# A linear attention stage in a software pipeline, and stack loads moved in a twelve-stage transformer kernel

**Profile.** How to read it: one execution, slowest core, us unless ns; L and a number is a source line. 1 busy time by engine, 2 the same in 40 slices (tenths; PEclk the granted TensorE clock), 3 DMA queues, 4 the chain that set the end, 5 groups by cost and what they waited for, 6 DMA issues and landing times. The chain is left out here.

```text
span 1551.8 us, 25894 instructions
## 1 busy us (share of the span) xinstructions
PE 1230.3 (79%) x9175; PEld 751.7 (48%) x9217; DVE 921.5 (59%) x2394; ACT 691.7 (45%) x1300; POOL 252.3 (16%) x525
## 2 busy tenths in 40 slices
PE   4786998686497497556999999999957669869993
PEld 2332334585243297344666666666646623323332
DVE  6539873433577454665676666766742265487746
ACT  2553874131452021101667675666623425526663
POOL 2211111353000254100000000000006512111110
PEclk8877999798798599765999999999977869979995
DMA  5424220394702476000000000000026641041100
GB/s 140 123 87 132 53 101 11 110 295 152 180 2 88 143 240 218 3 0 1 1 1 1 1 2 1 1 1 1 1 66 207 195 112 43 3 130 41 42 7 14
DMA packets 85599, 114.54 MB, mean 74 GB/s; under 512 B 11281, under 2 KB 65758, under 8 KB 85198
## 3 DMA queue, kind: packets, MB, share of 16 engines
q1 hardware_dynamic: 81026, 103.78, 22.7%
q0 software_dynamic: 4448, 9.12, 2.0%
HBM read 85.79 MB, written 26.61 MB: 72 GB/s over the span
## 5 line engine op out<-in xcount | busy, mean ns | idle before, releaser
L662 DVE TENSOR_REDUCE mx<-ps 128x4 f32<-128x1024 f32 (+1 forms) x128 | 153.6, 1222 | 69.8 <-PE ps L599 61.4
L805 PE MATMUL ps<-probs,vaug 128*32 128x256 f32 (+1 forms) x1792 | 146.3, 401 | 13.8 <-ACT probs L773 9.4
L2204 DVE CUSTOM_DVE_ANT_0 wring<-ps,probs 128x768 f32<-128x768 f32 x128 | 122.6, 958 | 57.2 <-PE ps L2076 56.8
L2160 ACT COPY qs<-ps 128x768 f32<-128x768 f32 x128 | 102.4, 801 | 97.7 <-PE ps L2083 97.7
L763 ACT ACTIVATE probs<-ps 128x1024 f32<-128x1024 f32 x96 | 98.3, 1024 | 85.6 <-PE ps L637 85.6
L768 ACT ACTIVATE probs<-ps 128x512 f32<-128x512 f32 x192 | 106.2, 594 | 54.5 <-PE ps L725 52.6
L2142 ACT ACTIVATE wring<-wring,r 128x768 f32<-128x768 f32 x128 | 120.7, 943 | 2.9 <-DVE r L2207 2.9
L236 POOL TENSOR_TENSOR rstd<-veps,mhalf 128x8 f32<-128x8 f32 x14 | 23.2, 1657 | 592.7 <-DVE veps L221 565.4
L599 PE MATMUL ps<-ks,qs 49*128 49x256 bf16 (+1 forms) x512 | 85.5, 376 | 40.4 <-DVE mx L657 11.6
L2083 PE MATMUL ps<-ident,wring 128*128 128x128 f32 x768 | 110.4, 281 | 3.2 <-DVE wring L2241 3.2
L2083 PEld LDWEIGHTS ps<-ident,wring 128*128 128x128 f32 x768 | 84.6, 141 | 39.6 <-issue 35.4
(11 more groups left out here) (311 smaller groups left out, 2350.1 us busy)
## 6 DMA issues: line engine op xcount, KB each, us to landing
wring<-in_L_ffn_w SPq DMA_DIRECT2D x19, 768.0 KB, 6.3
wring<-in_L_ffn_w SPq DMA_DIRECT2D x32, 384.0 KB, 4.2
wring<-in_L_ffn_w SPq DMA_DIRECT2D x19, 514.0 KB, 5.4
scr_q<-probs SPq DMA_DIRECT2D x10, 384.0 KB, 3.2
scr_k<-probs SPq DMA_DIRECT2D x27, 128.0 KB, 4.1
qs<-scr_q SPq DMA_DIRECT2D x18, 192.0 KB
probs<-in_L_ffn_w SPq DMA_DIRECT2D x8, 384.0 KB, 4.4
probs<-in_L_ffn_w SPq DMA_DIRECT2D x4, 768.0 KB, 6.2
```

What stands on the lines that cost most here:

```text
L662: dve.tensor_reduce(out, src, AX.X, ALU.max, negate=True).then_inc(a_max.sem, 1)
L805: ins = pe.matmul(ps[32 * j:32 * j + 32, self.av_bank(s), q0:S], vaug[:, s % 2, kt, j, :], probs[:, s % 2, j, at:at + S - q0], start=(kt = ...
L2160: act.copy(self.pT[:, g % 2, j, :, k * P:(k + 1) * P], self.buffer("turn", i, 0, KV).rearrange("p (t n) -> p t n", n=P)).then_inc(self.out ...
L2204: dve.tensor_tensor_reduce(self.sc[:, s, :], src, self.maskb[:, u // (2 * PR), :], 1.0, -3.0e38, ALU.add, ALU.max, self.top[:, s:s + 1]).t ...
```

**Starting point.**

- time, median of 3: 1553.27 us
- profiled execution, its own time: 1554.0 us
- its span: 1551.8 us
- mean granted TensorE clock: 0.868
- TensorE busy: 1230.3 us (79%)
- VectorE busy: 921.5 us (59%)
- ScalarE busy: 691.7 us (45%)
- GpSimd busy: 252.3 us (16%)
- linear stage, first to last instruction of its loop and end: 633.4 to 721.3 us
- stretch of the first attention: 24 to 100 us

**Task.**

```python
def _L2_attn_ref(query, Wq, bq, Wk, bk, Wv, bv, Wo, bo):     # B, L, E, H = (8, 256, 128, 16) as written; batch here is 4
    q, k, v = query @ Wq + bq, query @ Wk + bk, query @ Wv + bv
    ...
    q = softmax(to_heads(q), axis=-1)        # over the 8 values of a head
    k = softmax(to_heads(k), axis=-1)
    comp_q, comp_k = 1.0 - q, 1.0 - k
    idx = pi / 2 * arange(1, m + 1) / m
    feat = lambda x: concatenate([x * sin(idx), x * cos(idx)], axis=-1)
    def branch(qf, kf):
        kv = einsum('bhld,bhlm->bhdm', kf, v)
        z = 1.0 / maximum(einsum('bhld,bhd->bhl', qf, kf.sum(axis=2)), 1e-6)
        return einsum('bhld,bhdm,bhl->bhlm', qf, kv, z)
    attn = branch(feat(q), feat(k)) + branch(feat(comp_q), feat(comp_k))
    out = attn.transpose(2, 0, 1, 3).reshape(tgt_len, bsz, embed_dim)
    out = out @ Wo + bo
    return out.reshape(bsz, tgt_len, embed_dim)
```

**Patch.** In the linear stage the order over tiles is a pipeline five tiles deep, TensorE has an order of its own, the products with sine and cosine of k (f = 0 and 1) are made by ScalarE, and the transposed output lies in another buffer. In the attentions with a row maximum and no context, the loads for batch 1 follow the spills at once, and those of batches 2 and 3 are issued after groups 1 and 3 instead of 4 and 8. In the first cross attention a write to scratch moves from group 9 to the last group.

```diff
-                elif not self.maximum:
+                elif self.maximum:
+                    self.load_sync(sp, 1, 0, 8)
+                else:
                     self.load_sync(sp, 2, 0, 8)
                     self.load_sync(sp, 3, 0, 8)
...
-                if self.n == 1 and g == 9:
+                if self.n == 1 and g == G - 1:
...
-                elif not self.cross and g in (0, 4, 8):
-                    self.load_sync(sp, g // NQ + 1, 0, PAIRS)
+                elif not self.cross and g in (1, 3):
+                    self.load_sync(sp, g // 2 + 2, 0, PAIRS)
...
-        oT = hT
+        oT = wring[:, 0, 0:T]
...
         def order(self):
-            for t in range(NT + 1):
+            for t in range(NT + 5):
                 if t < NT:
                     yield "qkv", t
-                if t:
+                if 0 <= t - 1 < NT:
+                    yield "sum", t - 1
+                if 0 <= t - 4 < NT:
+                    yield "num", t - 4
+                if 0 <= t - 5 < NT:
+                    yield "out", t - 5
+                if t % 2 and 0 <= t - 3 < NT:
+                    yield "cos", (t - 3) // 2
+                if 0 <= t - 1 < NT:
                     yield "turn", t - 1
-                    if (t - 1) % 2:
-                        yield "kv", (t - 1) // 2
-                        for q in (t - 2, t - 1):
-                            yield "num", q
-            for t in range(NT):
-                yield "out", t
+                if t % 2 == 0 and 0 <= t - 2 < NT:
+                    yield "kv", t // 2 - 1
+                if t % 2 and 0 <= t - 3 < NT:
+                    yield "masked", (t - 3) // 2
...
         def tensor(self, pe):
+            for t in range(NT + 5):
+                if t == 0 or t % 2 == 0 and t < NT:
+                    self.qkv_tensor(pe, t)
+                if t % 2 == 0 and 0 <= t - 4 < NT:
+                    self.num_tensor(pe, t - 4)
+                if 0 <= t - 5 < NT:
+                    self.out_tensor(pe, t - 5)
+                if 0 <= t - 1 < NT:
+                    self.turn_tensor(pe, t - 1)
+                if t % 2 == 0:
+                    if t + 1 < NT:
+                        self.qkv_tensor(pe, t + 1)
+                    if 0 <= t - 3 < NT:
+                        self.num_tensor(pe, t - 3)
+                    if 0 <= t - 2 < NT:
+                        self.kv_tensor(pe, t // 2 - 1)
+            pe.wait_ge(l_oT.sem, l_oT.at(0, NT))
...
         def scalar(self, act):
+                elif what == "sum":
+                    act.wait_ge(tile_soft.sem, tile_soft.at(1, t + 1))
+                    if t >= 4 and t % 2 == 0:
+                        act.wait_ge(l_kv.sem, l_kv.at(0, t // 2 - 1))
+                    for f in range(2):
+                        ins = act.activation(self.kf[:, t % 4, f, :], self.z[:, t % 2, D:2 * D], ACT.Copy,
+                                             scale=self.trig[:, t % 2, f:f + 1])
+                    ins.then_inc(l_kc.sem, 1)
...
         def vector(self, dve):
-                    for f in range(4):
-                        tr = self.trig[:, t % 2, :]
-                        out = self.kf[:, t % 4, f, :]
-                        if f < 2:
-                            ins = dve.tensor_scalar(out, z[:, D:2 * D], tr[:, f:f + 1], None, ALU.mult)
-                        else:
-                            ins = dve.tensor_scalar(out, z[:, D:2 * D], 1.0, tr[:, f:f + 1], ALU.subtract, ALU.mult)
+                    for f in range(2, 4):
+                        ins = dve.tensor_scalar(self.kf[:, t % 4, f, :], z[:, D:2 * D], 1.0, self.trig[:, t % 2, f:f + 1],
+                                                ALU.subtract, ALU.mult)
                     ins.then_inc(l_kf.sem, 1)
```

More of the change, by code:

```diff
@@ L1567, in program @@
     tile_act = counter("tile_act", [NT, NT])
-    g_p = counter("g_p", [NT])
+    tile_soft = counter("tile_soft", [NT, NT])
     tile_tp = counter("tile_tp", [NT, NT])
@@ L1635, in turn_tensor @@
         def turn_tensor(self, pe, t):
-            pe.wait_ge(g_p.sem, g_p.at(0, t + 1))
+            pe.wait_ge(tile_soft.sem, tile_soft.at(0, t + 1))
             if t >= 2:
@@ L1723, in vector @@
                     do(dve.reciprocal(tot, tot))
-                    dve.tensor_tensor(pr, pr, wide(tot), ALU.mult).then_inc(g_p.sem, 1)
+                    dve.tensor_tensor(pr, pr, wide(tot), ALU.mult).then_inc(tile_soft.sem, 1)
             for c in range(2):
@@ L1740, in program @@
     l_z = counter("l_z", [NT])
-    l_sm = counter("l_sm", [NT])
     l_kf = counter("l_kf", [NT])
+    l_kc = counter("l_kc", [NT])
     l_v = counter("l_v", [NT])
@@ L1779, in order @@
         def order(self):
-            for t in range(NT + 1):
+            for t in range(NT + 5):
                 if t < NT:
                     yield "qkv", t
-                if t:
-                    yield "turn", t - 1
-                    if (t - 1) % 2:
-                        yield "kv", (t - 1) // 2
-                        for q in (t - 2, t - 1):
-                            yield "num", q
-            for t in range(NT):
-                yield "out", t
-        def tensor(self, pe):
[L1793 to L1811, removed]
-                    for f in range(4):
[L1813 to L1828, removed]
-                else:
-                    pe.wait_ge(l_o.sem, l_o.at(0, t + 1))
-                    pe.transpose(bank(5, t % 4 * P, t % 4 * P + P), self.o8(t), ident[:, :]).then_inc(l_otp.sem, 1)
-                    pe.wait_ge(l_oT.sem, l_oT.at(0, t + 1))
@@ L1837, in tensor, with qkv_tensor, turn_tensor, kv_tensor @@
                     ins.then_inc(l_y.sem, 1)
+        def qkv_tensor(self, pe, t):
+            pe.wait_ge(ln_hT.sem, ln_hT.at(self.norm, t // 4 + 1))
+            if t >= 2:
+                pe.wait_ge(l_z.sem, l_z.at(0, t - 1))
+            pe.matmul(bank(t % 2, 0, 3 * D), hT[:, t * P:(t + 1) * P], wt("L2_attn_q", 3),
+                      start=True, stop=True).then_inc(l_qkv.sem, 1)
+        def turn_tensor(self, pe, t):
+            pe.wait_ge(tile_soft.sem, tile_soft.at(1, t + 1))
+            if t >= 2 and t % 2 == 0:
+                pe.wait_ge(l_qTb.sem, l_qTb.at(0, t // 2))
+            pe.transpose(bank(4, t % 2 * P, t % 2 * P + P), self.z[:, t % 2, 0:D],
+                         ident[:, :]).then_inc(l_tp.sem, 1)
+        def kv_tensor(self, pe, b):
+            pe.wait_ge(l_v.sem, l_v.at(0, 2 * b + 2))
+            pe.wait_ge(l_kf.sem, l_kf.at(0, 2 * b + 2))
+            pe.wait_ge(l_kc.sem, l_kc.at(0, 2 * b + 2))
+            if b:
+                pe.wait_ge(l_kvm.sem, l_kvm.at(0, b))
+            for f in range(4):
+                for k in range(2):
+                    ins = pe.matmul(bank(2 + f // 2, f % 2 * self.AW, (f % 2 + 1) * self.AW),
+                                    self.kf[:, (2 * b + k) % 4, f, :], self.vx[:, 2 * b + k, :],
+                                    start=(k == 0), stop=(k == 1))
+            ins.then_inc(l_kv.sem, 1)
+        def num_tensor(self, pe, t):
+            b = t // 2
+            pe.wait_ge(l_kvm.sem, l_kvm.at(0, b + 1))
+            pe.wait_ge(l_cT.sem, l_cT.at(0, b + 1))
+            if t:
+                pe.wait_ge(l_read.sem, l_read.at(0, t))
+            for f in range(4):
+                lhs = (self.qT if f < 2 else self.cT)[:, t * P:(t + 1) * P]
+                ins = pe.matmul(bank(6 + f // 2, f % 2 * self.AW, (f % 2 + 1) * self.AW), lhs,
+                                self.kvm[:, b % 2, f, :], start=True, stop=True)
+            ins.then_inc(l_num.sem, 1)
+        def out_tensor(self, pe, t):
+            pe.wait_ge(l_o.sem, l_o.at(0, t + 1))
+            if t:
+                pe.wait_ge(l_oT.sem, l_oT.at(0, t))
+            pe.transpose(bank(5, t % 4 * P, t % 4 * P + P), self.o8(t), ident[:, :]).then_inc(l_otp.sem, 1)
         def o8(self, t):
@@ L1871, in vector @@
                         dve.wait_ge(l_kf.sem, l_kf.at(0, t - 1))
+                        dve.wait_ge(l_kc.sem, l_kc.at(0, t - 1))
                     dve.tensor_tensor(z, bank(t % 2, 0, 3 * D), brow[:, R_OF["L2_attn_q"]:R_OF["L2_attn_q"] + 3, :]
@@ L1877, in vector @@
                                       ALU.subtract).then_inc(l_sub.sem, 1)
-                elif what == "turn":
+                elif what == "sum":
                     qk = z[:, 0:2 * D].rearrange("p (h d) -> p h d", d=HD)
@@ L1884, in vector @@
                     dve.tensor_tensor(qk, qk, inv.unsqueeze(2).to_broadcast([P, 32, HD]),
-                                      ALU.mult).then_inc(l_sm.sem, 1)
-                    dve.wait_ge(l_sm.sem, l_sm.at(0, t + 1))
+                                      ALU.mult).then_inc(tile_soft.sem, 1)
+                elif what == "turn":
+                    dve.wait_ge(tile_soft.sem, tile_soft.at(1, t + 1))
                     if t >= 4 and t % 2 == 0:
                         dve.wait_ge(l_kv.sem, l_kv.at(0, t // 2 - 1))
-                    for f in range(4):
```

(17 more changed lines are left out.)

**Predicted.** No engine was full in the serial linear stage; reordered, VectorE's 48.5 us plus gaps, filling and draining set its length. The sum was 1553.3 - 28 (linear stage) - 9 (first attention) = 1516 us, range 1503 to 1532.

**Outcome.** The edit saved 2.6% of the run time.

The changed kernel takes 1511.34 us (median of 8 runs, 1507.47 to 1517.99) against 1552.65 us for the kernel before (median of 8, 1548.58 to 1554.22). The ratio is 0.9738 with a 95% interval of 0.972 to 0.9757: faster by 41.3 us. The profiled execution took 1509.31 us and its span is 1507.4 us.

The account below looks back on a forecast made before the run.

Parts of the forecast that it names:

- The linear stage: Linear attention stage, 632 to 722 us: reordered tiles fill the waits, 62 us in place of 90, so -28.
- The other term: Linear stage: about 4 us for small gaps, about 9 us, an estimate, for pipeline filling, draining and last projection.
- The products on ScalarE: Linear stage: two of four products leave VectorE for ScalarE, so half of 7.7 us goes, 3.9 us.
- The output transposes: Linear stage: output transposes move into the loop, giving waits another tile's work; no size of its own.
- The first attention: First attention: stack waits of 9.7 us and about 4 of 10.8 go, less 5 for row-maximum transfers and limits: -9.
- The scratch write: First cross attention: the scratch write moved to the last group lies off the path; 0.
- The later masked attention: Later masked attention: it hardly waits for stacks; 0.
- The way to slower: Early bulk loads delay row maxima 1 us per group, 32 in all; linear stage gains only 20: 1565 (slower 0.02).

Follow-up runs that it names:

- the first part alone: The kernel before with only the linear stage of the change, loads and scratch write unmoved: 1521.95 us against 1552.76, ratio 0.9808.

**Why the prediction was right.**

The main cause of the 41.3 us is that the linear attention stage was serial, and that the change's new order fills its waits with other tiles' work. The stage took 96.7 us before and 69.2 us after, from its norm to the next. With the linear stage of the change alone the kernel took 1521.95 us against 1552.76, and the stage 69.0 us; with the whole change, but the two products given back to VectorE, the stage took 72.8 us. The order without the products is thus worth 23.9 us.

- **The linear stage, predicted -28: right, with 27.5.** The reasoning was that no engine was full (VectorE busy 52.35 of 90 us), that every wait could be covered, and that VectorE's own work plus small gaps and the filling of the pipeline would be the new length, 62 us. The same stretch takes 62 us, with VectorE busy for 47.63 (48.5 was predicted). VectorE's waits in it fell from 35.2 to 12.3 us. The other term, 13 us for gaps and for filling and draining, had no row behind it. It measured 14.4 us, 12.8 of them in the first 20 and the last 22 us, so its kind was right; that its size came so close is partly luck.
- **The products on ScalarE, predicted -3.9 within that sum: right beside the new order, and only there.** In the pipeline they are worth 3.6 us (72.8 against 69.2). In the serial order, with nothing else changed, one trace gave 1.1 us (96.7 to 95.6), on another chip, on which the untouched latent attention was 0.6% faster. VectorE then waits 2.3 us longer in all: 2.0 more for ScalarE and 2.0 more for the next projection, less 1.7 elsewhere.
- **The output transposes, moved into the loop: in the sum without a size.** Put back behind the loop, they cost 4.3 us, by one trace, taken on that other chip.
- **The first attention, predicted -9: right in size, with 10.4, but not for the reasons given alone.** With the loads alone it went from 114.4 to 102.8 us, and the kernel took 1543.55 us. The 9.7 us of waits for stacks in its later part are gone, as foretold, and the waits for stacks before that fell from 10.8 to 7.5 us, where 4 us were counted. The row maxima behind the bulk loads cost 7.5 us of waits, where 5 were allowed for together with other limits. So the waits give 9.7 + 3.3 - 7.5 = 5.5 us in place of 8.7. The sum left out that TensorE's busy time would fall too, from 76.5 to 71.5 us for the same matmuls, while the granted clock of the last third rose from 0.78 to 0.99: 5.5 + 5.0 makes the 10.4. That the total came close is partly luck, the more so as this busy time varies between the four traces with the loads in their old place (72.3 to 78.2 us; 70.5 to 71.6 in the four with them moved).
- **The scratch write, predicted 0 because it "lies off the path": wrong, by about 6 us.** Nobody in that stage waits for the write itself, which made it look free. But it is 2.5 MB in front of the stack loads and the row maxima of the next group. With the write alone moved the first cross attention went from 138.9 to 132.5 us and the kernel took 1545.92 us. The issues behind it took 5.69 us instead of 2.26, TensorE waited 3.2 us for row maxima, its clock fell to 0.50 behind that, and its busy time in the stage was 3.0 us longer.
- **The later masked attention, predicted 0: right**, 117.7 to 118.1 us with the whole change, 118.7 with the loads alone. If it moved at all, it became slower by less than 1 us.
- **The way to slower, row maxima held up by 1 us in every group:** it exists but is small, 7.5 us in four waits of the first attention, and less than the stack waits (13.0 us) give back.

The three parts measured alone make 30.8 + 9.2 + 6.8 = 46.8 us, the whole change 41.3. The stages that changed make 27.5 + 10.4 + 6.6 = 44.5 in the profiled executions. The two sums don't contradict each other: the first part alone has an interval of 22 to 38 us, and the first expert mixture, which no edit reaches but by the place of the scratch write, took between 115.4 and 125.6 us in the eight profiled executions. A difference of that size between two kernels isn't a cause.

**What to carry to other kernels.**

In this stage no engine was busy for more than 60% of the time and each wait was for the same tile. There it paid to reorder before moving work: giving two products to an idle engine was worth about 1 us or less in the serial order, and 3.6 us once the order had made VectorE the limit. The length of the new stage was forecast well by the busiest engine's work, less what moves away, plus some 14 us of 62 for small gaps, filling and draining. A bulk transfer that nobody waits for isn't off the path if small transfers that somebody waits for are issued behind it by the same engine: look at what comes next in that list, and put it behind the last of them. And where waits of TensorE go away, look at its granted clock on both sides: here the matmuls themselves took 3.0 and 5.0 us less in the two attentions, about as much again as the waits.

**What the runs showed of the hardware that was not expected.**

A large write held up the issuing of what came after it: six stack loads, which take SyncE 2.26 us to issue, took 5.64 to 5.69 us behind a 2.5 MB write in all four traces that have it there, though that write's own issue took 0.41 us. A single wait of TensorE of 3.2 us was followed by a granted clock of 0.50 in 213 to 216 us and 0.56 in 216 to 220 us, so by a stretch at 1.2 GHz, where it had run at 1.00 before; without the wait the clock stayed at 1.00.
